# Gather index on ScalarE's queue, xs ahead of the convolution weights, and v/o low parts in turn: a fused embedding, attention and feed-forward kernel on eight cores

## The chip, the cores and the metric

The kernel runs on all 8 cores of one Trainium2 chip, one row of the batch on each core, with no traffic between them. The metric is the device time in microseconds of the slowest core, as the median of several runs.

## What is computed

Each core takes 512 token ids and computes, all in float32:

```python
x  = emb[ids] * sqrt(128) + positions            # 512 x 128
x  = x.T                                         # 128 channels x 512 positions
xc = conv1d(x padded by 2 on the left, conv_w, 3 taps) + conv_b
y0 = concat([x,  einsum(softmax(x,  axis=channels), spos0)])
y1 = concat([xc, einsum(softmax(xc, axis=channels), spos1)])
h  = concat([y0, y1])                            # 512 x 512, four groups of 128 rows
h  = h + attention(layernorm(h))                 # causal, one head, width 512; it adds its own input again
h  = h + ffn(layernorm(h))                       # weights and activations rounded to int8 steps
```

The attention normalises its input once more, multiplies it by q, k, v and output weights (512 x 512 each), and works on its 512 rows.

## The kernel before

One program, written by hand for five engines: each engine has its list of instructions in order, and semaphores tie the lists together. All 512 rows of a core are in SBUF throughout, as four tiles of 128 partitions.

A float32 product is made of three matmuls on parts of a number: a high part (the value rounded by a copy to the type that TensorE takes) and a low part (the value minus its high part). A product is then high by high, high by low, low by high. So each weight chunk needs, after its load, a copy for the high part and a subtraction for the low part. The product of the q and k weights (`acc`, chunks 0 to 3 of 128 rows, function `qk_terms`) and of the v and output weights (`vo_bank`, function `vo_chunk`) depend on no token, and are computed ahead of and between the token work.

The start runs like this. SP's queue issues the halves of the q/k weights one by one, then positions, convolution weights, bias and `spos`. It then waits for the third of four gathers (`sp.wait_ge(gathered[2], 16)`) and issues the last q/k chunk and four chunks of 512 KB with v and output weights side by side. `idx` (2 KB) is the second issue on SP's queue; ScalarE's queue issues the first k half. POOL makes constants, waits for `idx`, and issues four indirect DMAs that gather `xs` from the embedding table.

VectorE makes low parts and part of the high parts. Its list for this stage is written out at the end of its block: the q/k parts of chunks 0 to 2, the convolution parts, `tok_xs` (scale and position, then the row maximum for the first softmax), `tok_x_lo`, the first softmax, chunk 3, the `spos` parts, the first selection, the maximum of the convolution, and then the o low parts between the statistics of h and the second softmax. A wait on `gather_issued` keeps the first q low part behind the first gather's issue.

ScalarE makes the other high parts and takes results out of PSUM: `tok_x` (x_hi), the exponentials of the first softmax, the convolution (`tok_conv`), the selection, then the first two v/o chunks, the exponentials of the second softmax, `tok_ext`, the last two v/o chunks, and so on.

POOL, after the gathers, computes `h[:, 0, :]` as x_hi + x_lo (`tok_h`), the q low part of chunk 3 (`wq_late_lo_part`), the four v low parts (`wvo_lo_part`, each as soon as the high parts of its chunk are there), and then the constants of the layer norms (`ln_constants`), on which the normalised z and its transposition on TensorE (`z_t`) wait.

TensorE runs the q/k terms of chunks 0 to 2, transposes xs (`tok_x`), the convolution, the selection, chunk 3, `tok_ext(0)`, `qk_last`, then all v/o terms of output tiles 0 and 1, chunk by chunk, and those of tiles 2 and 3 with the transpositions of z between them. From there it is attention and the feed-forward part, which the change doesn't touch.

Of the kernel before, what the change touches and what calls it, by code (L numbers as in the profile page):

```python
# [50 lines left out]
def cols(i, n=1):  # L51
    return slice(i * P, (i + n) * P)
# [6 lines left out]
def program(nc, x_idx, emb, pos, conv_w, conv_b, spos, wqk, wvo, gamma, beta, ffn_w, ffn_b, out):  # L59
    with ExitStack() as ctx:  # L60
# [8 lines left out]
        issued = sb("issued", [P, 1])  # L69
# [98 lines left out]
        q1_loaded = sem("q1_loaded")  # L168
        qk_loaded = [sem(f"qk_loaded{c}") for c in range(NT)]
# [8 lines left out]
        gather_issued = sem("gather_issued")  # L178
# [3 lines left out]
        wq_late_lo_ready = sem("wq_late_lo_ready")  # L182
# [86 lines left out]
        @block.sync  # L269
        def _(sp):  # L270
            def pair(dst, src, c, loaded):
                sp.dma_start(dst[:, c, :, :], src[c * P:(c + 1) * P, :, :]).then_inc(loaded[c], 16)

            sp.dma_start(raw_qk[:, 0, 0, :], wqk[0:P, 0, :]).then_inc(q0_loaded, 16)
            sp.dma_start(idx[:, :], x_idx).then_inc(idx_loaded, 16)
            sp.dma_start(raw_qk[:, 1, 0, :], wqk[P:2 * P, 0, :]).then_inc(q1_loaded, 16)
            sp.dma_start(raw_qk[:, 1, 1, :], wqk[P:2 * P, 1, :]).then_inc(qk_loaded[1], 16)
            for a in range(2):
                sp.dma_start(raw_qk[:, 2, a, :], wqk[2 * P:3 * P, a, :]).then_inc(qk_loaded[2], 16)
# [24 lines left out]
        def _(pool):  # L304
# [24 lines left out]
            def wq_late_lo_part(c):  # L329

                pool.wait_ge(wqk_hi_ready, c + 1)
                pool.tensor_tensor(wqk_lo[:, c, 0, :], raw_qk[:, c, 0, :], wqk_hi[:, c, 0, :].bitcast(F32),
                                   ALU.subtract).then_inc(wq_late_lo_ready, 1)

            def tok_h():

                pool.wait_ge(x_lo_ready, 1)
                pool.tensor_tensor(h[:, 0, :], x_hi[:, PAD:].bitcast(F32), x_lo[:, PAD:].bitcast(F32), ALU.add)\
                    .then_inc(h_ready[0], 1)

            def wvo_lo_part(c, a):

                pool.wait_ge(wvo_hi_ready, c + 1)
                pool.tensor_tensor(wvo_lo[:, c, a, :], raw_vo[:, c, a, :], wvo_hi[:, c, a, :].bitcast(F32),  # L344
                                   ALU.subtract).then_inc(wvo_lo_ready, 1)
# [79 lines left out]
            wvo_lo_part(1, 0)  # L425
            wvo_lo_part(2, 0)
            wvo_lo_part(3, 0)
# [25 lines left out]
        def _(act):  # L453
# [3 lines left out]
            def weight_hi(raw, hi, c, loaded, ready):  # L457
                act.wait_ge(loaded[c], 2 * 16 if loaded is qk_loaded and c == 2 else 16)
# [184 lines left out]
        def _(pe):  # L643
# [32 lines left out]
            def tok_conv():  # L676
                pe.wait_ge(small_split, 4)
                pe.wait_ge(x_hi_ready, 1)
                for n, w in enumerate((conv_hi, conv_lo, conv_hi)):
                    if n == 2:  # L680
# [21 lines left out]

            def qk_terms(c, terms):

                for n in terms:
# [7 lines left out]
                    if n == 0 and c != 2:  # L713
                        pe.wait_ge(wk_hi_ready, (1, 2, 2, 3)[c])
# [4 lines left out]
            def qk_last(tiles):  # L719

                c = NT - 1
                pe.wait_ge(wq_late_lo_ready, 1)
# [4 lines left out]
            def vo_chunk(pair, c):  # L727

                if pair == 0:
                    pe.wait_ge(wvo_hi_ready, c + 1)  # L730
                tiles = (2 * pair, 2 * pair + 1)
                order = [(n, j) for n in range(3) for j in tiles]
                if c == NT - 1:
                    order.sort(key=lambda nj: nj[1])
                for k, (n, j) in enumerate(order):
                    l, r = ((wvo_hi, wvo_hi), (wvo_hi, wvo_lo), (wvo_lo, wvo_hi))[n]
                    if pair == 0 and n == 1:
                        pe.wait_ge(wo_lo_ready, c + 1)
                    if pair == 0 and n == 2:
                        pe.wait_ge(wvo_lo_ready, c + 1)  # L740
                    if pair == 1 and c == 0 and n == 0:
# [131 lines left out]
            qk_terms(2, (2,))  # L873
            tok_conv()
            tok_sel(0)
# [10 lines left out]
            vo_chunk(1, 0)  # L886
            z_t(0)
            vo_chunk(1, 1)
            z_t(1)
            vo_chunk(1, 2)  # L890
            z_t(2)
            vo_chunk(1, 3)
# [35 lines left out]
        def _(dve):  # L928
# [26 lines left out]
            def wk_lo_part(c):  # L955
                dve.wait_ge(*((wqk_hi_ready, 3) if c == 2 else (wk_hi_ready, (1, 2, 2, 3)[c])))
# [9 lines left out]

            def tok_xs():
# [6 lines left out]
                dve.wait_ge(xs_ready, NT)  # L974
                dve.tensor_reduce(nmx[:, 0, :], xs[:, :, :], AX_X, ALU.max, negate=True).then_inc(tok_max, 1)
# [214 lines left out]
            dve.wait_ge(gather_issued, 1)  # L1190
# [15 lines left out]
            wo_lo_part(0)  # L1206
            h_statistics(1, 0)
            h_means(1, 0)
            h_statistics(2, 2)
# [132 lines left out]
```

## Time and profile before

| | us |
|---|---|
| median of three runs | 91.55 (91.45 to 92.09) |
| profiled execution, device time | 90.51 |
| its span, slowest core (core 7) | 88.7 |
| spans of all cores | 87.1 to 88.7 |
| TensorE matmul busy | 80.7 (91%) |
| VectorE busy | 65.9 (74%) |
| ScalarE busy | 42.4 (48%) |
| POOL busy | 46.2 (52%) |

Spans are from the first to the last instruction on a core; the device time holds some 1.8 us more. Busy times are sums over the whole span and say nothing of one stage; ends of matmuls are modelled, and a matmul's shown duration overlaps the next one's start.

### The profile page before, as it was taken

How to read it: one execution, taken by the hardware profiler on the slowest of the kernel's cores; microseconds unless marked ns; L12 is line 12 of the kernel's file. 1: busy time of each engine (PE TensorE's matmuls, PEld its weight loads, DVE VectorE, ACT ScalarE, POOL GpSimd, SP SyncE). 2: the span in 40 equal slices, each digit the busy share in tenths (PEclk: the TensorE clock that was granted, in tenths of full speed). 3: DMA queues.
4: the chain of work that ended last, by engine and by line, in shares of the span. 5: the costliest groups of instructions: out<-in, count | busy, mean ns of one | idle time of the engine just before them, and what ended most of it. 6: DMA issues, size and time to landing. Idle time of an engine off the chain costs nothing.

```text
span 88.7 us, 1328 instructions; the slowest of 8 cores (87.1 to 88.7 us)
## 1 busy us (share of the span) xinstructions
PE 80.7 (91%) x452; PEld 64.7 (73%) x452; DVE 65.9 (74%) x127; ACT 42.4 (48%) x93; POOL 46.2 (52%) x73
## 2 busy tenths in 40 slices
PE   5999698999999799999999999999999999998710
PEld 5974575758876478887799989889999867854500
DVE  0243739589999978999999399889657737889860
ACT  4212040857899527976092202341368548558200
POOL 5057800138739878869600800069963602677860
PEclk9999999999999999999999999999999999999998
DMA  1997942999997200000000000000000000030035
GB/s 36 296 131 213 313 106 39 292 231 273 317 335 210 87 0 4 0 0 7 7 0 0 0 0 0 0 0 7 0 0 0 0 0 0 0 118 0 0 144 211
DMA packets 4502, 7.49 MB, mean 84 GB/s; under 512 B 976, under 2 KB 2000, under 8 KB 4496
## 3 DMA queue, kind: packets, MB, share of 16 engines
q1 hardware_dynamic: 3936, 6.63, 27.1%
q10 hardware_dynamic: 432, 0.52, 1.6%
q0 software_dynamic: 128, 0.26, 1.3%
q8 instruction: 3, 0.05, 0.2%
q14 instruction: 3, 0.02, 0.1%
HBM read 6.36 MB, written 1.05 MB: 84 GB/s over the span
## 4 chain that ended last, share of the span: by engine, by line
PE 58%; DMA 18%; ACT 6%; POOL 5%; issue 5%; DVE 2%; SPq 1%; DVEq 0%; POOLq 0%
PE acc L648 13%; PE acc L766 13%; DMA raw_vo<-in_wvo 9%; PE acc L743 6%; DMA xs<-in_emb,idx 6%; PE tr L792 6%; DMA idx<-in_x_idx 4%; PE acc L863 3%; PE tok L792 3%; POOL wvo_lo L344 3%; PE acc L819 3%; PE acc L811 3%; PE acc L812 3%; ACT wvo_hi L455 2%; POOL xs L323 2%
## 5 line engine op out<-in xcount | busy, mean ns | idle before, releaser
L455 ACT ACTIVATE wqk_hi<-acc 128x512 fp32r<-128x512 f32 x8 | 4.8, 598 | 12.8 <-PE acc L766 6.4
L648 PE MATMUL acc<-zt_hi,qk_hi 128*128 128x256 f32 x32 | 9.1, 285 | 0.0
L648 PE MATMUL acc<-zt_hi,qk_lo 128*128 128x256 f32 x32 | 9.0, 280 | 0.0
L648 PE MATMUL acc<-zt_lo,qk_hi 128*128 128x256 f32 x32 | 9.0, 280 | 0.0
L930 DVE TENSOR_TENSOR wqk_lo<-acc,wqk_hi 128x512 fp32r<-128x512 f32 x8 | 5.4, 680 | 2.9 <-ACT wqk_hi L455 2.8
L344 POOL TENSOR_TENSOR wvo_lo<-raw_vo,wvo_hi 128x512 fp32r<-128x512 f32 x4 | 6.1, 1531 | 2.1 <-ACT wvo_hi L455 2.1
L930 DVE TENSOR_TENSOR wqk_lo<-raw_qk,wqk_hi 128x512 fp32r<-128x512 f32 x7 | 4.7, 690 | 3.2 <-ACT wqk_hi L455 1.6
L323 POOL DMA_INDIRECT xs<-in_emb,idx x4 | 4.8, 1206 | 3.8 <-DMA idx<-in_x_idx 3.1
L384 POOL TENSOR_SCALAR raw_qk<-raw_qk 128x512 f32<-128x512 f32 x4 | 3.1, 774 | 7.1 <-issue 7.1
L510 ACT ACTIVATE zt<-tok,bet,gam 128x128 f32<-128x128 f32 x16 | 6.0, 470 | 1.2 <-PE tok L755 1.2
L455 ACT ACTIVATE wqk_hi<-raw_qk 128x512 fp32r<-128x512 f32 (+1 forms) x4 | 2.9, 737 | 7.7 <-DMA raw_qk<-in_wqk 7.7
L766 PE MATMUL acc<-vo_hi,zt_hi 128*128 128x512 f32 x16 | 6.4, 402 | 0.0
L766 PE MATMUL acc<-vo_hi,zt_lo 128*128 128x512 f32 x16 | 6.3, 395 | 0.0
L766 PE MATMUL acc<-vo_lo,zt_hi 128*128 128x512 f32 x16 | 6.3, 394 | 0.0
L716 PE MATMUL acc<-wqk_hi 128*128 128x512 f32 x16 | 5.3, 460 | 0.9 <-DVE wqk_hi L953 0.9
L648 PEld LDWEIGHTS acc<-zt_lo,qk_hi 128*128 128x128 f32 x32 | 6.0, 188 | 0.0
L648 PEld LDWEIGHTS acc<-zt_hi,qk_hi 128*128 128x128 f32 x32 | 6.0, 188 | 0.0
L648 PEld LDWEIGHTS acc<-zt_hi,qk_lo 128*128 128x128 f32 x32 | 6.0, 188 | 0.0
L393 POOL TENSOR_SCALAR fsm<-fsm 128x1 f32<-128x1 f32 x4 | 1.0, 252 | 8.4 <-ACT h L546 8.0
L404 POOL TENSOR_TENSOR raw_qk<-raw_qk,fb_bc 128x512 f32<-128x512 f32 x4 | 5.1, 1282 | 0.4 <-DVE raw_vo L1073 0.4
L379 POOL PARTITION_ALL_REDUCE ws_bc<-ex x1 | 2.0, 1954 | 5.7 <-issue 5.7
L716 PEld LDWEIGHTS acc<-wqk_hi 128*128 128x128 f32 x16 | 3.2, 221 | 2.3 <-issue 1.3
(187 smaller groups left out, 247.7 us busy)
## 6 DMA issues: line engine op xcount, KB each, us to landing
raw_vo<-in_wvo SPq DMA_DIRECT2D x4, 512.0 KB, 9.0
raw_qk<-in_wqk SPq DMA_DIRECT2D x5, 256.0 KB, 6.3
raw_qk<-in_ffn_w SPq DMA_DIRECT2D x1, 1024.0 KB, 8.3
out<-raw_vo SPq DMA_DIRECT2D x3, 256.0 KB, 2.1
raw_qk<-in_wqk SPq DMA_DIRECT2D x1, 512.0 KB, 5.1
raw_qk<-in_wqk ACTq DMA_DIRECT2D x1, 256.0 KB, 3.5
pos_sb<-in_pos SPq DMA_DIRECT2D x1, 256.0 KB, 8.6
fb_bc<-in_ffn_b SPq DMA_DIRECT2D x1, 256.0 KB, 8.5
```

The costliest lines, as they stand in the source:

```text
L323: pool.indirect_dma_start(xs[:, j, :], None, emb, bass.IndirectOffsetOnAxis(ap=idx[:, j:j + 1].bitcast(U32), axis=0)).then_inc(gathered[j] ...
L344: pool.tensor_tensor(wvo_lo[:, c, a, :], raw_vo[:, c, a, :], wvo_hi[:, c, a, :].bitcast(F32), ALU.subtract).then_inc(wvo_lo_ready, 1)
L384: pool.tensor_scalar(raw_f[:, c, :], raw_f[:, c, :], 1.0, ROUND, ALU.mult, ALU.add)\
L404: pool.tensor_tensor(h2b[:, i, :], h2[:, i, :], fb_bc[:, :], ALU.add).then_inc(h2b_ready, 1)
L455: return act.activation(dst, src, ACT.Copy, **kw)
L510: ins = act.activation(zt[:, i % 2, c, :], z_bank[i % 2][:, cols(c)], ACT.Identity, bias=bet[:, c:c + 1], scale=gam[:, c:c + 1])
L648: ins = pe.matmul(out_ap, l, r, start=(n == 0), stop=(n == len(terms) - 1))
L716: pe.matmul(acc[j][:, :], l[:, c, 0, cols(j)], r[:, c, 1, :], start=(c == 0 and n == 0), stop=False)
L743: ins = pe.matmul(vo_bank[j][:, :], l[:, c, 0, cols(j)], r[:, c, 1, :], start=(c == 0 and n == 0), stop=(c == NT - 1 and n == 2))
L766: ins = pe.matmul(acc[i % 2][:, :], l[:, c, cols(i)], r[:, c, :], start=(c == 0 and n == 0), stop=(c == NT - 1 and n == 2))
L792: pe.matmul(s_bank[i][:, 0:w], l[:, c, cols(i)], r[:, c, 0:w], start=(c == 0 and t == 0), stop=False)
L930: return dve.tensor_tensor(dst, full, hi.bitcast(F32), ALU.subtract)
```

## The change

- `idx` is asked for first on ScalarE's queue, ahead of the first k half; SP's queue no longer has it.
- Chunk 2 of the q/k weights gets a semaphore for each half; ScalarE copies the q half and the k half by themselves, and VectorE takes the q low part ahead of the k low part.
- The wait on `gather_issued`, with the memset that released it, is gone: VectorE's first q low part runs at once.
- VectorE's list: `tok_xs` and the row maximum (`tok_x_max`) come ahead of the convolution parts; the `spos` parts and the statistics of h tile 0 come ahead of the maximum of the convolution; the q low part of chunk 3 is VectorE's; `tok_sel_lo(1)` comes ahead of the last o low part, the first two `qk_lo` parts ahead of two means.
- `h[:, 0, :]` is copied by ScalarE straight from PSUM.
- POOL, after the gathers, makes only the four v low parts, each after VectorE's o low part of the same chunk.
- TensorE: three of four third-term matmuls of chunk 2 run ahead of the convolution and one after it, the convolution's first three matmuls wait only for the high weights, and the v/o terms of tiles 0 and 1 are issued term by term with the chunks interleaved.

```diff
@@ SP
             sp.dma_start(raw_qk[:, 0, 0, :], wqk[0:P, 0, :]).then_inc(q0_loaded, 16)
-            sp.dma_start(idx[:, :], x_idx).then_inc(idx_loaded, 16)
             sp.dma_start(raw_qk[:, 1, 0, :], wqk[P:2 * P, 0, :]).then_inc(q1_loaded, 16)
...
-            sp.wait_ge(wq_late_lo_ready, 1)
+            sp.wait_ge(wq_lo_ready, NT)
@@ POOL
-                    if j == 0:
-                        pool.memset(issued[:, :], 0.0).then_inc(gather_issued, 1)
...
+            def wv_lo_part(c):
+                pool.wait_ge(wo_lo_ready, c + 1)
+                pool.tensor_tensor(wvo_lo[:, c, 0, :], raw_vo[:, c, 0, :], wvo_hi[:, c, 0, :].bitcast(F32),
                                    ALU.subtract).then_inc(wvo_lo_ready, 1)
...
-            pool.wait_ge(xs_ready, NT)
-            tok_h()
-            wq_late_lo_part(3)
-            wvo_lo_part(0, 0)
...
+            for c in range(NT):
+                wv_lo_part(c)
@@ ScalarE
+            def wk2_hi():
+                act.wait_ge(qk_loaded[2], 16)
+                copy(wqk_hi[:, 2, 1, :], raw_qk[:, 2, 1, :]).then_inc(wk2_hi_ready, 1)
...
+            def tok_h():
+                copy(h[:, 0, :], x_bank[:, :]).then_inc(h_ready[0], 1)
...
+            act.dma_start(idx[:, :], x_idx).then_inc(idx_loaded, 16)
             act.dma_start(raw_qk[:, 0, 1, :], wqk[0:P, 1, :]).then_inc(qk_loaded[0], 16)
             wq_hi(0, q0_loaded)
             wq_hi(1, q1_loaded)
-            weight_hi(raw_qk, wqk_hi, 2, qk_loaded, wqk_hi_ready)
+            wq_hi(2, q2_loaded)
+            wk2_hi()
             tok_x()
             tok_exp_rows(0, xs)
+            act.wait_ge(x_lo_ready, 1)
+            tok_h()
             act.wait_ge(conv_loaded, 3 * 16)
             tok_conv()
@@ TensorE
             tok_x()
-            qk_terms(2, (2,))
+            qk_third(2, range(NT - 1))
             tok_conv()
+            qk_third(2, (NT - 1,))
             tok_sel(0)
...
             qk_last(QK_ORDER)
-            vo_chunk(0, 0)
-            vo_chunk(0, 1)
+            vo_first(0, 0)
+            vo_first(0, 1)
+            vo_first(1, 0)
+            vo_first(0, 2)
+            vo_first(1, 1)
             tok_sel(1)
-            vo_chunk(0, 2)
-            vo_chunk(0, 3)
+            vo_first(1, 2)
+            vo_first(2, 0)
+            vo_first(2, 1)
+            vo_first(3, 0)
+            vo_first(2, 2)
             tok_ext(1)
+            vo_first(3, 1)
+            vo_first(3, 2)
@@ VectorE
             wk_lo_part(0)
-            dve.wait_ge(gather_issued, 1)
             wq_lo_part(0)
             wk_hi(1)
             wk_lo_part(1)
             wq_lo_part(1)
+            wq_lo_part(2)
             wk_lo_part(2)
-            wq_lo_part(2)
+            tok_xs()
+            tok_x_max()
             conv_parts()
-            tok_xs()
             tok_x_lo()
+            spos_parts()
             tok_softmax(0)
+            h_statistics(1, 0)
             wk_hi(3)
             wk_lo_part(3)
-            spos_parts()
+            wq_lo_part(3)
             tok_sel_lo(0)
+            wo_lo_part(0)
             tok_conv_max()
-            wo_lo_part(0)
-            h_statistics(1, 0)
+            h_statistics(2, 2)
             h_means(1, 0)
-            h_statistics(2, 2)
             wo_lo_part(1)
             tok_softmax(1)
             wo_lo_part(2)
             h_statistics(3, 1)
+            tok_sel_lo(1)
             wo_lo_part(3)
-            tok_sel_lo(1)
+            qk_lo_part(0)
+            qk_lo_part(1)
             h_means(3, 1)
             h_means(3, 2)
-            qk_lo_part(0)
-            qk_lo_part(1)
             normalise(0)
```

## Rows read from the trace of the kernel before

**Rows 1.** The page's 40 slices: busy tenths of TensorE, mean share of DMA engines.

```profile
PE   5999698999999799999999999999999999998710
...
DMA  1997942999997200000000000000000000030035
```

**Rows 2.** Waits up to 31 us: engine, line, releaser, total us, times, longest.

```profile
PE acc L716 <- DVE wqk_hi L953: 0.9, 1, 0.9
```

**Rows 3.** Chain of work that ended last: start us, us, what.

```profile
1.16 3.25 DMA idx<-in_x_idx
...
8.63 4.97 DMA xs<-in_emb,idx
...
31.92 1.39 PE acc L743 x6
```

**Rows 4.** Time line, 14 to 34 us: start, us, engine, line, operation, tiles [idle before].

```profile
14.97 0.84 PE L665 MATMUL tr<-ident,xs 128*128 128x128 f32 x4 [0.37 <-DVE xs L972]
...
15.85 0.60 ACT L455 ACTIVATE x_hi<-tr 128x512 fp32r<-128x512 f32 x1 [3.42 <-PE tr L665]
...
17.79 0.19 ACT L469 ACTIVATION_READ_ACCUMULATOR tok<-xs,nmx 128x1 f32 x1
...
21.38 0.68 DVE L979 TENSOR_REDUCE nmx<-tok 128x4 f32<-128x512 f32 x1
...
22.54 1.06 ACT L455 ACTIVATE wvo_hi<-raw_vo 128x1024 fp32r<-128x1024 f32 x1 [0.85 <-DMA raw_vo<-in_wvo]
...
23.50 0.32 ACT L469 ACTIVATE tok<-tok,nmx 128x128 f32<-128x128 f32 x1
...
23.68 1.30 POOL L344 TENSOR_TENSOR wvo_lo<-raw_vo,wvo_hi 128x512 fp32r<-128x512 f32 x1 [0.62 <-ACT wvo_hi L455]
...
25.35 2.02 ACT L455 ACTIVATE wvo_hi<-raw_vo 128x1024 fp32r<-128x1024 f32 x2
...
26.50 3.49 POOL L344 TENSOR_TENSOR wvo_lo<-raw_vo,wvo_hi 128x512 fp32r<-128x512 f32 x2 [1.53 <-ACT wvo_hi L455]
...
27.67 1.18 DVE L930 TENSOR_TENSOR wvo_lo<-raw_vo,wvo_hi 128x512 fp32r<-128x512 f32 x1
...
33.09 0.70 POOL L360 TENSOR_TENSOR ln<-ln,minus_half 128x2 f32<-128x2 f32 x1
```

**Rows 5.** Time line, 31 to 46 us: the second transposition of z.

```profile
34.98 0.60 PE L755 MATMUL tok<-ident,z 128*128 128x128 f32 x4
```

**Rows 6.** Time line, 0 to 14 us.

```profile
0.73 0.40 ACTq L578 DMA_DIRECT2D raw_qk<-in_wqk  x1
...
1.63 0.43 SPq L276 DMA_DIRECT2D raw_qk<-in_wqk  x1
...
6.84 0.69 DVE L930 TENSOR_TENSOR wqk_lo<-raw_qk,wqk_hi 128x512 fp32r<-128x512 f32 x1 [1.43 <-POOL issued L327]
...
6.98 1.38 POOL L323 DMA_INDIRECT xs<-in_emb,idx  x1 [0.17 <-issue]
...
8.63 1.00 POOL L323 DMA_INDIRECT xs<-in_emb,idx  x1 [0.27 <-issue]
...
9.08 0.43 DVE L953 CAST wqk_hi<-raw_qk 128x512 fp32r<-128x512 f32 x1 [1.54 <-DMA raw_qk<-in_wqk]
```

**Rows 7.** DMA issues: tensors, queue, count, KB each, median us from issue to landing.

```profile
raw_qk<-in_wqk ACTq DMA_DIRECT2D x1, 256.0 KB, 3.5
...
out<-raw_vo ACTq DMA_DIRECT2D x2, 128.0 KB, 2.2
```

**Rows 8.** Tile xs up to 30 us: duration min/median/max ns, starts; issue to landing.

```profile
L323 POOL DMA_INDIRECT xs<-in_emb,idx x4: 999/1225/1377, 5.4 to 9.9; - x4
...
DMA to landing us min/median/max: 3.9/5.7/7.6
```

**Rows 9.** Time line of TensorE, 4 to 32 us.

```profile
13.52 1.08 PE L716 MATMUL acc<-wqk_lo,wqk_hi 128*128 128x512 f32 x4
```

**Rows 10.** Chain that ended last on core 4, 8 to 16 us.

```profile
11.47 3.37 DMA xs<-in_emb,idx
```

More of the change, by code:

```diff
@@ L68, in program @@
         idx = sb("idx", [P, NT], I32)
-        issued = sb("issued", [P, 1])
         pos_sb = sb("pos_sb", [P, NT, E])
@@ L168, in program @@
         q1_loaded = sem("q1_loaded")
+        q2_loaded = sem("q2_loaded")
         qk_loaded = [sem(f"qk_loaded{c}") for c in range(NT)]
@@ L177, in program @@
         wk_hi_ready = sem("wk_hi_ready")
-        gather_issued = sem("gather_issued")
+        wk2_hi_ready = sem("wk2_hi_ready")
         wqk_hi_ready = sem("wqk_hi_ready")
@@ L181, in program @@
         wq_lo_ready = sem("wq_lo_ready")
-        wq_late_lo_ready = sem("wq_late_lo_ready")
         wvo_hi_ready = sem("wvo_hi_ready")
@@ L274, in _ @@
             sp.dma_start(raw_qk[:, 0, 0, :], wqk[0:P, 0, :]).then_inc(q0_loaded, 16)
-            sp.dma_start(idx[:, :], x_idx).then_inc(idx_loaded, 16)
             sp.dma_start(raw_qk[:, 1, 0, :], wqk[P:2 * P, 0, :]).then_inc(q1_loaded, 16)
             sp.dma_start(raw_qk[:, 1, 1, :], wqk[P:2 * P, 1, :]).then_inc(qk_loaded[1], 16)
-            for a in range(2):
-                sp.dma_start(raw_qk[:, 2, a, :], wqk[2 * P:3 * P, a, :]).then_inc(qk_loaded[2], 16)
+            sp.dma_start(raw_qk[:, 2, 0, :], wqk[2 * P:3 * P, 0, :]).then_inc(q2_loaded, 16)
+            sp.dma_start(raw_qk[:, 2, 1, :], wqk[2 * P:3 * P, 1, :]).then_inc(qk_loaded[2], 16)
             sp.dma_start(pos_sb[:, :, :], pos.rearrange("(j p) e -> p j e", p=P)).then_inc(pos_loaded, 16)
@@ L325, in gather @@
                         bass.IndirectOffsetOnAxis(ap=idx[:, j:j + 1].bitcast(U32), axis=0)).then_inc(gathered[j], 16)
-                    if j == 0:
-                        pool.memset(issued[:, :], 0.0).then_inc(gather_issued, 1)
[L329 to L344, printed above, removed]
+            def wv_lo_part(c):
+                pool.wait_ge(wo_lo_ready, c + 1)
+                pool.tensor_tensor(wvo_lo[:, c, 0, :], raw_vo[:, c, 0, :], wvo_hi[:, c, 0, :].bitcast(F32),
                                    ALU.subtract).then_inc(wvo_lo_ready, 1)
@@ L457, in weight_hi @@
             def weight_hi(raw, hi, c, loaded, ready):
-                act.wait_ge(loaded[c], 2 * 16 if loaded is qk_loaded and c == 2 else 16)
+                act.wait_ge(loaded[c], 16)
                 copy(hi[:, c, :, :], raw[:, c, :, :]).then_inc(ready, 1)
@@ L676, in tok_conv @@
             def tok_conv():
-                pe.wait_ge(small_split, 4)
+                pe.wait_ge(small_split, 3)
                 pe.wait_ge(x_hi_ready, 1)
                 for n, w in enumerate((conv_hi, conv_lo, conv_hi)):
+                    if n == 1:
+                        pe.wait_ge(small_split, 4)
                     if n == 2:
@@ L701, in tok_conv_t, with qk_third @@
                 ins.then_inc(conv_t_ps, 1)
+            def qk_third(c, tiles):
+                pe.wait_ge(wq_lo_ready, c + 1)
+                for j in tiles:
+                    pe.matmul(acc[j][:, :], wqk_lo[:, c, 0, cols(j)], wqk_hi[:, c, 1, :], start=False, stop=False)
             def qk_terms(c, terms):
@@ L712, in qk_terms @@
                         pe.wait_ge(wq_lo_ready, c + 1)
-                    if n == 0 and c != 2:
-                        pe.wait_ge(wk_hi_ready, (1, 2, 2, 3)[c])
+                    if n == 0:
+                        pe.wait_ge(*((wk2_hi_ready, 1) if c == 2 else (wk_hi_ready, (1, 2, 2, 3)[c])))
                     for j in range(NT):
@@ L721, in qk_last @@
                 c = NT - 1
-                pe.wait_ge(wq_late_lo_ready, 1)
+                pe.wait_ge(wq_lo_ready, NT)
                 for j in tiles:
@@ L725, in qk_last, with vo_first, vo_chunk @@
                       .then_inc(qk_ps, 1)
[L727 to L731, printed above, removed]
+            def vo_first(c, term):
+                pe.wait_ge(*((wvo_hi_ready, c + 1), (wo_lo_ready, c + 1), (wvo_lo_ready, c + 1))[term])
+                l, r = ((wvo_hi, wvo_hi), (wvo_hi, wvo_lo), (wvo_lo, wvo_hi))[term]
+                for j in range(2):
+                    ins = pe.matmul(vo_bank[j][:, :], l[:, c, 0, cols(j)], r[:, c, 1, :],
+                                    start=(c == 0 and term == 0), stop=(c == NT - 1 and term == 2))
+                    if c == NT - 1 and term == 2:
+                        ins.then_inc(vo_ps, 1)
+            def vo_chunk(c):
+                tiles = (2, 3)
                 order = [(n, j) for n in range(3) for j in tiles]
-                if c == NT - 1:
+                if c in (0, NT - 1):
                     order.sort(key=lambda nj: nj[1])
@@ L736, in vo_chunk @@
                     l, r = ((wvo_hi, wvo_hi), (wvo_hi, wvo_lo), (wvo_lo, wvo_hi))[n]
[L737 to L741, printed above, removed]
+                    if c == 0 and n == 0:
                         pe.wait_ge(qk_lo_ready, QK_ORDER.index(j) + 1)
@@ L879, in _ @@
             qk_last(QK_ORDER)
-            vo_chunk(0, 0)
-            vo_chunk(0, 1)
-            tok_sel(1)
-            vo_chunk(0, 2)
-            vo_chunk(0, 3)
+            vo_first(0, 0)
[3 more added lines that the diff above has]
+            vo_first(1, 1)
+            tok_sel(1)
+            vo_first(1, 2)
[3 more added lines that the diff above has]
+            vo_first(2, 2)
             tok_ext(1)
-            vo_chunk(1, 0)
+            vo_first(3, 1)
+            vo_first(3, 2)
+            vo_chunk(0)
             z_t(0)
-            vo_chunk(1, 1)
+            vo_chunk(1)
             z_t(1)
-            vo_chunk(1, 2)
+            vo_chunk(2)
             z_t(2)
-            vo_chunk(1, 3)
+            vo_chunk(3)
             v_tile(0)
@@ L955, in wk_lo_part @@
             def wk_lo_part(c):
-                dve.wait_ge(*((wqk_hi_ready, 3) if c == 2 else (wk_hi_ready, (1, 2, 2, 3)[c])))
+                dve.wait_ge(*((wk2_hi_ready, 1) if c == 2 else (wk_hi_ready, (1, 2, 2, 3)[c])))
                 sub(wqk_lo[:, c, 1, :], raw_qk[:, c, 1, :], wqk_hi[:, c, 1, :]).then_inc(wk_lo_ready, 1)
@@ L965, in wo_lo_part, with tok_x_max @@
                 sub(wvo_lo[:, c, 1, :], raw_vo[:, c, 1, :], wvo_hi[:, c, 1, :]).then_inc(wo_lo_ready, 1)
+            def tok_x_max():
+                dve.wait_ge(xs_ready, NT)
+                dve.tensor_reduce(nmx[:, 0, :], xs[:, :, :], AX_X, ALU.max, negate=True).then_inc(tok_max, 1)
             def tok_xs():
```

5 lines of the change are left out of this document (removed).

## Prediction, made before the changed kernel ran

> **What bounds the kernel now.** I read the page's slices first, then the waits up to 31 us, the chain of work that ended last, and the time line of the first 36 us. The slices [rows 1] show TensorE at nine tenths from the 15th slice (31 us) to the 36th (80 us): from there the end is set by TensorE's own matmuls, and no part of the change removes one. All the change can do is bring that busy stretch forward. Ahead of it TensorE waits for transfers and for operands. The longest such wait on TensorE up to 31 us is 0.9, for the k half of chunk 1 [rows 2]. The chain [rows 3] says what set the start of the busy stretch: the transfer of idx, the gather of xs (the third landed at 8.63 + 4.97 = 13.60), then (SP issues the last weights only when it has) the transfer of the second v/o chunk, its ScalarE copy (22.54 to 23.60, behind a wait of 0.85 for that transfer), and behind the copy, on the same engine, the exponentials of the convolution half, from 23.50 [rows 4]. From there ScalarE and POOL run almost without a gap to the last v low part, which ends at 26.50 + 3.49 = 29.99 [rows 4]; the layer-norm constants follow it on POOL.
>
> The first point from which TensorE runs through to 80 us is the second transposition of z, at 34.98 [rows 5]. It starts 34.98 - 23.50 = 11.48 us after the exponentials. So I work out two things: when the exponentials start after the change, and how long it then is to that transposition.
>
> **The gather and the DMA queues.** idx is now the first issue on ScalarE's queue, at 0.73 [rows 6], no longer the second on SP's at 1.16; it landed 3.25 us after that, at 4.41 [rows 3]. The shift has two bounds. The 256 KB k half, first on ScalarE's queue before, needed 3.5 us [rows 7], so idx lands by 0.73 + 3.5 = 4.2, a gain of 0.2. The 128 KB stores on that queue need 2.2 [rows 7], which gives 2.9, a gain of 1.5. I take 3.4, a gain of 1.0, as 2 KB is nearer to the small end. The k half itself is issued one issue (0.43 [rows 6]) later, and its copy too; what hides this is that TensorE, once through chunk 0, waits for the k half of chunk 1 until 9.08 [rows 2, 6]. The third gather then ends near 8.6 instead of 8.63 + 1.00 = 9.63.
>
> That isn't when it lands. The four gathers are issued over 4.5 us (5.4 to 9.9), yet land 7.6 us after issue for the first and 3.9 for the last [rows 8]: at 13.0 and 13.8. The DMA engines are at 0.7 to 0.9 in slices 2 to 5 (to 11 us) and at 0.4 in the sixth [rows 1]. I read this as gathers that stand behind loads of SP on the engines that are furthest behind. An earlier issue alone then moves little. What does move is SP's queue: with idx gone, every later issue comes up by 1.63 - 1.16 = 0.47 [rows 3, 6]. Bounds for the landing of the third gather: 0 (the engines were the limit throughout) and 1.0 + 0.47 (both shifts in full). I take 0.45. Then SP issues the last weights 0.45 earlier, and the copy of the second v/o chunk starts at 22.09; it takes 1.06, the exponentials follow 0.96 behind its start [rows 4], at 23.05.
>
> The guard is gone that kept VectorE's first q low part behind the first gather. A gather with such a subtraction beside it took 1.38, one with VectorE idle at its start 1.00 [rows 6]: 0.38 for an overlap, once or twice. It comes off the 1.0 above, so it stays within the bounds. The q low part itself, 1.4 us earlier, gains nothing, since its matmuls end long before 9.08.
>
> The Trainium skill, "SBUF — State Buffer", section "Who interferes with whom", speaks against taking that guard away: a GpSimd-issued DMA can't have its descriptors written while VectorE holds the shared port pair. [...]
>
> **VectorE's order to the exponentials.** Their other operand is the row maximum of the convolution. The k half of chunk 1 landed at 9.05 (the copy starts at 9.08 [rows 6]); TensorE is then busy with chunks 1 and 2 until 13.52 + 1.08 = 14.60 by the modelled end [rows 9], some 14.3 without the overlap of that end with the next start. Before, xs came behind the split of the convolution weights and the first transposition was at 14.97 [rows 4]; now xs comes first, and the transposition follows the matmuls directly, at 14.3. x_hi came 0.88 behind it, the end of the first exponentials (17.98) 2.13 behind that [rows 4]: now 15.2 and 17.3. Then VectorE runs in a row: softmax 0.9 (a product as long as a subtraction, a short reciprocal), statistics 0.68, a copy of 0.43, four subtractions of 0.69 (k, q, selection, o) and the maximum, 0.68 [rows 4, 6], 5.45 together: 22.75. That is ready before 23.05, by 0.3 only. The q low part of chunk 3 (moved here from POOL), the spos split and the first statistics (both now ahead of the maximum) are hidden by the v/o transfer as long as it lands after 21.7.
>
> The copy of x into h moves from POOL to ScalarE (0.6, like x_hi) between the first exponentials and the convolution copy; it is done by 17.9, before the convolution's matmuls end. The split of weight chunk 2 gives some 0.4 (behind the k half a copy of one half, 0.6, in place of both, 1.06 as for v/o [rows 4]), which lies under chunk 1's matmuls. The three third-term matmuls put ahead of the convolution fill the time of the x_hi copy.
>
> **v/o in turn.** POOL's v low part of a chunk now waits for VectorE's o low part of it, and POOL has no other subtraction. From the exponentials (0): the third v/o copy 1.85 to 2.92 (25.35 and half of 2.02 [rows 4]); o low part to 3.6; v low part at 1.30 (as the second one took; the last two took 3.49 together [rows 4]) to 5.0; meanwhile the selection's high part (4.35) and low part (5.05); the last o low part to 5.75; the last v low part to 7.1. Before, that end stood at 29.99 - 23.50 = 6.5. From it the constants of the second group take POOL until 33.09 + 0.70 = 33.79, that is 3.8; normalisation and hand-over 0.6: 7.1 + 4.4 = 11.5, against 11.48. TensorE arrives there first: two matmuls (a third of 1.39), six (1.39 [rows 3]), a transposition (0.60 [rows 5]) and six, 3.8 after the last v low part, and waits 0.6 where it waited for nothing. So the interleaved v/o matmuls save TensorE time that POOL's chain takes back: 0.0.
>
> **Sum.** 0.45 from the transfers, 0.0 from the rest. The profiled execution took 90.51 (span 88.70 and 1.81 around it), so 90.06; the median shown is 91.55, 1.04 above, so I forecast 91.1.
>
> **The rivals.**
> *The gather lands earlier by both shifts.* For it: the last of core 4's gathers landed only 3.37 after its issue [rows 10], so there the issue was the limit. Against it: 7.6 for the first one on core 7. Then the transfer is off the path and VectorE's row decides: 22.75 by full durations, perhaps 0.5 less where they overlap. A gain of 0.75 to 1.25: some 90.5, 90.3 at the least.
> A rule of the Trainium skill stands beside it, "DMA: Bandwidth & Descriptors", section "Queues, rings and completion order": an engine goes round the queues that have work, packet by packet, so that gathers wouldn't stand behind SP's backlog. The first gather's 7.6 us [rows 8] doesn't look like that.
> *Nothing moves*, and "unguarded" as its worst form: the gather lands with the backlog as before, 91.5. Unguarded: the copy and two subtractions of chunk 0, 0.43 + 0.69 + 0.69 = 1.8 [rows 6], now lie beside the first gather. If they hold it up in full, the issue is 1.8 - 1.0 = 0.8 later than before; with half of that hidden by the backlog, 91.9. The 0.38 above speaks against the full price.
> *Slower: POOL's chain.* The order in turn puts four subtractions in a row behind the third v/o copy, 0.69 + 1.30 + 0.69 + 1.30. The last two v low parts took 3.49 together and the o low part beside them 1.18 [rows 4]. If they stay that slow, their sum is 0.69 + 1.75 + 1.18 + 1.75 = 5.4, not 4.0: 1.4 later, less 0.45, 92.5. For it: those durations. Against it: VectorE's work meanwhile (maximum, selection, softmax) reads PSUM, and the slow ones overlapped each other, which the order now forbids. It decides once the last v low part ends more than 7.5 us after the exponentials' start.
>
> **How the numbers follow.** The forecast 50% (90.7 to 91.5 for shifts of 0 to 0.9), the early gather 25%, no movement 14%, the slow chain 11%. The range reaches to the cases on both sides, 90.2 to 92.1, and leaves out the far ends of the first and last. Over 1% (0.92 us, about what a measurement of this kernel can tell from no change) faster: most of the early gather and the tail of the forecast, 0.27; slower: the slow chain and little else, 0.11; within 1%: 0.62.
>
> **What would show it.** Right: idx landed by 3.4, gathers still together near 13, exponentials of the convolution near 23.0 behind the second v/o copy, v low parts of 1.30, a TensorE wait of some 0.6 ahead of the second transposition of z, and from there as before. Wrong: the gathers landing near 12 (early gather), subtractions of 1.2 and 1.75 in the v/o stage (slow chain), or a TensorE gap behind 35 us that wasn't there.

## The result: slower, and where the profile after puts it

The changed kernel took 94.06 us (median of four runs, 93.75 to 94.51), the kernel before beside it 91.5 (90.98 to 92.09): a ratio of 1.035 with an interval of 1.030 to 1.041. The forecast was 91.1 with a range up to 92.1, so the time lies outside it, on the side that had the smallest chance. Some executions in the experiments further down ran 1.5 to 9% longer than the others of their kernel, the longest of them with cores of one die at a lower granted clock; the ratios leave these out, the medians do not.

The profiled execution took 94.51, 4.00 more than that of before. Core 2 is now the slowest, with a span of 92.7 (the cores have 89.2 to 92.7, where they had 87.1 to 88.7). The slices of its page answer to [rows 1]:

```profile
PE   5900999999999999899999999999999999998720
...
PEclk9998556999999999999999999999999999999995
DMA  0996944999329700000000000000000000020036
```

TensorE's third and fourth slices (4.6 to 9.3 us), 9 and 9 before, are 0 and 0. Behind that gap the granted clock falls to 5 and 6 tenths, up to 16 us. The page lists TensorE as busy there, but busy at half speed. The waits up to 40 us say what the gap waited for; before, the largest such wait of TensorE was 0.9 [rows 2]:

```profile
DVE wqk_hi L965 <- DMA raw_qk<-in_wqk: 6.0, 1, 6.0
...
PE acc L715 <- ACT wqk_hi L434: 4.4, 1, 4.4
```

The time line of the same core, first the issues, then the stretch where TensorE starts:

```profile
0.73 0.40 ACTq L565 DMA_DIRECT2D idx<-in_x_idx  x1
...
1.16 0.46 ACTq L566 DMA_DIRECT2D raw_qk<-in_wqk  x1
1.17 0.42 SPq L274 DMA_DIRECT2D raw_qk<-in_wqk  x1
...
8.55 0.63 ACT L434 ACTIVATE wqk_hi<-raw_qk 128x512 fp32r<-128x512 f32 x1 [2.90 <-DMA raw_qk<-in_wqk]
8.72 0.43 DVE L965 CAST wqk_hi<-raw_qk 128x512 fp32r<-128x512 f32 x1 [6.04 <-DMA raw_qk<-in_wqk]
...
9.30 2.04 PE L715 MATMUL acc<-wqk_hi 128*128 128x512 f32 x4 [4.44 <-ACT wqk_hi L434]
```

Of the first k half, VectorE makes the high part as soon as it lands: at 8.72. The copy of ScalarE at 8.55 is that of the *second* q half, issued by SP at 1.17. The first matmul needs the copies of the first halves, so it is the one of 8.72 that it waits for; the profile names ScalarE because its copy ended last, by 0.03. In the kernel before, the k half of chunk 0 was there at 4.24 on core 7, and the first matmul ran at 4.83. Across the eight cores the k half landed at 4.24 to 5.33 before and at 6.35 to 8.70 after.

From issue to landing, in the page's DMA issues, it needed 7.5 us where it had needed 3.5 [rows 7], and `idx`, 2 KB, needed 4.4:

```profile
raw_qk<-in_wqk ACTq DMA_DIRECT2D x1, 256.0 KB, 7.5
...
idx<-in_x_idx ACTq DMA_DIRECT2D x1, 2.0 KB, 4.4
```

The table of stretches has busy times, then TensorE's granted clock, the DMA engines' share and GB/s:

```profile
0.00:5.00 5.00, 3.81 (x34) 3.54 (x34) 0.53 (x3) 1.28 (x1) 1.26 (x13) 1.00 0.56 116
5.00:9.00 4.00, 0.00 (x0) 0.00 (x0) 0.28 (x1) 1.08 (x2) 2.26 (x3) 0.95 0.78 170
...
10.00:12.00 2.00, 2.00 (x7) 1.52 (x6) 1.97 (x4) 1.26 (x2) 1.02 (x1) 0.50 1.05 340
...
14.00:16.00 2.00, 2.00 (x7) 1.52 (x7) 1.67 (x4) 0.00 (x0) 0.00 (x0) 0.64 0.40 100
16.00:20.00 4.00, 4.00 (x22) 3.30 (x21) 0.00 (x0) 0.00 (x0) 0.00 (x0) 1.00 1.08 282
```

TensorE ran no matmul from 5 to 9 us; after that its granted clock was 0.50, the 1.2 GHz level, and back at 1.00 (2.4 GHz) from 16 us. Four matmuls took 2.04 there and 1.08 before [rows 9].

The column of the granted clock has to be read with care: it can show 1.00 where the matmuls ran at half speed. Core 0 of the same execution:

```profile
10.00:12.00 2.00, 2.00 (x6) 1.57 (x5) 1.99 (x4) 1.27 (x2) 1.21 (x2) 1.00 0.99 319
```

It has 6 matmuls of 512 columns in 2 us, about as many as core 2 at 0.50 (7), and they start 0.43 us apart; further down is a stretch with 11, 0.23 apart. By these distances q/k matmuls ran at half speed on all eight cores of the changed kernel, for 3 to 6 us.

The chain of work that ended last (start, us, what) shows that everything behind it merely comes later; [rows 3 to 5] answer to it:

```profile
1.17 7.36 DMA raw_qk<-in_wqk
8.55 0.64 ACT wqk_hi L434
9.30 10.42 PE acc L715 x32
19.71 0.45 PE tr L656 x4
...
27.65 1.24 ACT tok L453 x7
...
33.16 1.30 POOL wvo_lo L328
...
38.28 0.56 DVE z L1023
38.88 0.66 PE tok L758 x4
```

`idx`, the gather and the v/o transfers, which led before, are gone from it. The second transposition of z stands at 38.88, 3.90 behind 34.98 [rows 5]: of the 4.00 us lost, all but 0.1 is lost ahead of the point that the prediction took for its sum.

### The profile page after: what moved, and what is told of

It reads as the page before. It is cut to its first block, busy times and chain, and to the rows that moved or that the text cites. A ratio compares the mean times of both kernels' runs of the same rounds, so it can differ in the third digit from the quotient of the medians.

```text
span 92.7 us, 1326 instructions; the slowest of 8 cores (89.2 to 92.7 us)
## 1 busy us (share of the span) xinstructions
PE 81.5 (88%) x451; PEld 66.7 (72%) x452; DVE 63.9 (69%) x128; ACT 43.0 (46%) x95; POOL 41.5 (45%) x70
## 4 chain that ended last, share of the span: by engine, by line
PE 62%; DVE 8%; DMA 8%; ACT 7%; POOL 6%; issue 4%; SPq 0%; DVEq 0%; POOLq 0%
PE acc L639 12%; PE acc L769 12%; PE acc L715 11%; DMA raw_qk<-in_wqk 8%; PE tr L795 5%; ACT tok L453 3%; PE acc L746 3%; PE tok L795 3%; PE acc L866 3%; POOL wvo_lo L328 3%; PE acc L822 3%; PE acc L814 3%; PE acc L815 2%; PE tok L758 2%; DVE wqk_lo L942 1%
## 5 line engine op out<-in xcount | busy, mean ns | idle before, releaser
L328 POOL TENSOR_TENSOR wvo_lo<-raw_vo,wvo_hi 128x512 fp32r<-128x512 f32 x4 | 5.2, 1296 | 18.0 <-DVE wvo_lo L942 18.0
L715 PE MATMUL acc<-wqk_hi 128*128 128x512 f32 x16 | 5.8, 496 | 4.4 <-ACT wqk_hi L434 4.4
L715 PEld LDWEIGHTS acc<-wqk_hi 128*128 128x128 f32 x16 | 3.8, 249 | 5.6 <-ACT wqk_hi L434 4.7
L321 POOL DMA_INDIRECT xs<-in_emb,idx x4 | 4.2, 1062 | 4.8 <-DMA idx<-in_x_idx 3.8
L434 ACT ACTIVATE wqk_hi<-raw_qk 128x512 fp32r<-128x512 f32 x5 | 3.1, 629 | 5.9 <-DMA raw_qk<-in_wqk 5.8
L368 POOL TENSOR_SCALAR raw_qk<-raw_qk 128x512 f32<-128x512 f32 x4 | 2.5, 616 | 7.5 <-DVE raw_qk L1198 7.5
L965 DVE CAST wqk_hi<-raw_qk 128x512 fp32r<-128x512 f32 x3 | 1.3, 418 | 6.0 <-DMA raw_qk<-in_wqk 6.0
L715 PE MATMUL acc<-wqk_lo,wqk_hi 128*128 128x512 f32 x16 | 5.1, 451 | 0.0
```

Source lines behind the costliest of these rows:

```text
L321: pool.indirect_dma_start(xs[:, j, :], None, emb, bass.IndirectOffsetOnAxis(ap=idx[:, j:j + 1].bitcast(U32), axis=0)).then_inc(gathered[j] ...
L328: pool.tensor_tensor(wvo_lo[:, c, 0, :], raw_vo[:, c, 0, :], wvo_hi[:, c, 0, :].bitcast(F32), ALU.subtract).then_inc(wvo_lo_ready, 1)
L434: return act.activation(dst, src, ACT.Copy, **kw)
L715: pe.matmul(acc[j][:, :], l[:, c, 0, cols(j)], r[:, c, 1, :], start=(c == 0 and n == 0), stop=False)
```

## The experiments

Ratios are to the kernel before, run on the same chip in the same batch. That kernel had medians of 90.80, 91.36 and 91.68 us in the three batches of these runs, so times of different batches can't be set side by side; ratios can.

**Which part costs the time.** First `idx` back on SP's queue, the rest as in the change:

```diff
@@ SP, behind the first q half
+            sp.dma_start(idx[:, :], x_idx).then_inc(idx_loaded, 16)
@@ ScalarE
-            act.dma_start(idx[:, :], x_idx).then_inc(idx_loaded, 16)
```

> The changed kernel with idx as the second issue on SP's queue again; the rest of the change stays. Theory K (the first k half, now behind idx on ScalarE's queue, lands some 3 us late and holds up TensorE's first matmul): the k half lands by 4.2 to 5.3 us again, the first q/k matmul starts near 4.8 to 5.7, and the time is 90.8 to 92, about that of the kernel before. Rival R (the new order on VectorE and POOL costs the time): it stays at 93.5 to 94.5.

Measured: 91.41, ratio 1.0085 (1.0037 to 1.0133). The k half landed at 4.21 to 5.47, the first matmul came at 4.81 to 6.07. Core 2, time line:

```profile
5.50 0.43 DVE L965 CAST wqk_hi<-raw_qk 128x512 fp32r<-128x512 f32 x1 [2.81 <-DMA raw_qk<-in_wqk]
...
6.25 0.63 ACT L435 ACTIVATE wqk_hi<-raw_qk 128x512 fp32r<-128x512 f32 x1 [0.42 <-DMA raw_qk<-in_wqk]
```

VectorE's copy of the k half is again ahead of ScalarE's of the second q half. Then the other way round, the kernel before with nothing but that move:

```diff
@@ SP
-            sp.dma_start(idx[:, :], x_idx).then_inc(idx_loaded, 16)
@@ ScalarE, ahead of the first k half
+            act.dma_start(idx[:, :], x_idx).then_inc(idx_loaded, 16)
```

> The kernel before with one edit: idx first on ScalarE's queue, ahead of the first k half. Theory K: the k half lands at 6.3 to 8.7 us, the first q/k matmul starts at 7 to 9.3, and the time is 93.3 to 94.6. Rival R: 91 to 92.

Measured: 93.07, ratio 1.0244 (1.0164 to 1.0324), the k half at 5.89 to 8.01. Core 2, with the order of the two copies turned round as in the change:

```profile
7.25 0.63 ACT L454 ACTIVATE wqk_hi<-raw_qk 128x512 fp32r<-128x512 f32 x1 [1.63 <-DMA raw_qk<-in_wqk]
7.61 0.43 DVE L953 CAST wqk_hi<-raw_qk 128x512 fp32r<-128x512 f32 x1 [4.92 <-DMA raw_qk<-in_wqk]
```

So one line of the change, the place of `idx`, makes some 2.5% of the 3.5%; the rest of the change together about 0.85% (0.4 to 1.3).

**Why the k half is late.** Four arrangements of the first issues. First the k half ahead of `idx` on ScalarE's queue:

```diff
@@ ScalarE
-            act.dma_start(idx[:, :], x_idx).then_inc(idx_loaded, 16)
             act.dma_start(raw_qk[:, 0, 1, :], wqk[0:P, 1, :]).then_inc(qk_loaded[0], 16)
+            act.dma_start(idx[:, :], x_idx).then_inc(idx_loaded, 16)
```

> The changed kernel with the two issues on ScalarE's queue exchanged: k half first, idx second. Theory K: k half by 4.2 to 5.3, idx behind it by 4.5 to 5.6, time 90.8 to 92. Rival R: 93.5 to 94.5.

Measured: 93.25, ratio 1.0196 (1.0081 to 1.0311): above what was expected. The k half was early (4.17 to 5.80), but `idx` was not: 5.92 to 7.25, where from the second place on SP's queue it had landed at 4.42 to 5.56. On the slowest core, in its chain:

```profile
1.16 6.08 DMA idx<-in_x_idx
...
12.61 4.18 DMA xs<-in_emb,idx
```

Now the gather is the bound there: its last quarter landed at 16.79. Next, `idx` on SP's queue, and a transfer of 16 bytes in one piece, read by nothing, ahead of the k half:

```diff
@@ SP, behind the first q half
+            sp.dma_start(idx[:, :], x_idx).then_inc(idx_loaded, 16)
@@ ScalarE
-            act.dma_start(idx[:, :], x_idx).then_inc(idx_loaded, 16)
+            act.dma_start(one_sb[:, :], x_idx[0:1, :]).then_inc(one_loaded, 16)
             act.dma_start(raw_qk[:, 0, 1, :], ...)
```

> As the run with idx back on SP's queue, but with another transfer ahead of the k half on ScalarE's queue: 16 bytes to one partition, a single piece in place of the 128 of idx. So the k half is again issued one issue later. Theory K1 (it is the 128 small pieces of idx, in turn with SP's large ones, that the k half waits for): the k half lands by 4.6 to 5.7, 91 to 92.3. Theory K2 (the later issue alone loses the place among SP's loads): the k half lands at 6.3 to 8.7, 93.3 to 94.6.

Measured: 92.36, ratio 1.0126 (1.0033 to 1.022), the k half at 4.40 to 6.75, between the two theories: a later issue goes with up to 2.3 us by itself (core 5, 4.42 before and 6.75 here), and the change costs more than that. Two things differ: a single piece stands ahead of the k half and not 128, and SP issued the second q half at 1.63 here, at 1.17 in the change, where `idx` had left SP's queue. Hence the next run: the change with a 16-byte transfer as SP's second issue, which puts the second q half back to 1.55 to 1.64 while `idx` with its 128 pieces stays ahead of the k half.

```diff
@@ SP, behind the first q half
+            sp.dma_start(one_sb[:, :], x_idx[0:1, :]).then_inc(one_loaded, 16)
```

> The change as it is, with one more transfer of 16 bytes in one piece as SP's second issue (nothing reads it), so that the second q half is again issued near 1.6 us and not at 1.17, beside the k half at 1.16. In the change and in the run with idx alone moved, the k half landed 0.1 to 0.9 us behind the second q half on every core; with the 16-byte transfer ahead of it and the second q half at 1.6 it landed 0.6 to 3 us ahead of the second q half. Theory S (the k half lost its place to the second q half, which moved up when idx left SP's queue): it lands at 4.4 to 6.8 us, ahead of the second q half on every core, the first q/k matmul is at 5.0 to 7.3, and the time is 1.0 to 1.6% over the kernel before. Theory P (the 128 pieces of idx ahead of it on its own queue hold it up): it still lands at 5.9 to 8.7, behind or beside the second q half, the first matmul is at 6.5 to 9.3, and the time is 2.5 to 3.5% over the kernel before.

Measured: 92.81, ratio 1.0128 (1.0065 to 1.019). The k half landed ahead of the second q half on every core, by 0.7 to 1.4 us, at 4.75 to 7.44; core 2:

```profile
7.12 0.43 DVE L969 CAST wqk_hi<-raw_qk 128x512 fp32r<-128x512 f32 x1 [4.44 <-DMA raw_qk<-in_wqk]
...
8.29 0.63 ACT L437 ACTIVATE wqk_hi<-raw_qk 128x512 fp32r<-128x512 f32 x1 [3.37 <-DMA raw_qk<-in_wqk]
```

Theory S holds for the order and the time, less so for the landings and the first matmul, which came at 5.34 to 8.04 (their late ends are 0.6 and 0.7 above its bounds): adding a transfer made the kernel faster. The k half's own issue came 0.43 later and the second q half's 0.46 earlier, so the two 256 KB halves met, and the one that TensorE's start waits for landed last. The order is not the whole of it. The late landings here, 6.86 to 7.44, are those of cores 1, 2, 5 and 7, whose DMA engines moved 141 to 147 GB/s up to 9 us; on the other four they moved 162 to 168, and the k half landed at 4.75 to 5.24. The changed kernel splits in the same way: 140 to 145 GB/s and landings at 7.09 to 8.70 on cores 0, 2, 5 and 6, 182 to 185 and 6.35 to 6.60 on the others, where the kernel before has 171 to 183 on every core. So the later issue and the lost place go with 1.0 to 2.4 us at a full rate, and with 2.4 to 3.7 where the rate is low as well. Why the rate is low on some cores stays open. Last, `idx` alone on ScalarE's queue, and the k half second on SP's:

```diff
@@ SP, behind the first q half
+            sp.dma_start(raw_qk[:, 0, 1, :], wqk[0:P, 1, :]).then_inc(qk_loaded[0], 16)
@@ ScalarE
-            act.dma_start(raw_qk[:, 0, 1, :], wqk[0:P, 1, :]).then_inc(qk_loaded[0], 16)
```

> The changed kernel with the first k half as the second issue on SP's queue; idx is alone on ScalarE's queue. Theory K (the loss is what stands ahead of the k half on its queue): k half by 4.7 to 5.7, idx by 4.0 to 5.2, gathers where they were (third landed at 12.7 to 13.9), 90.8 to 92.0. If idx so early makes the gathers land early after all: third gather by 12.2, 90 to 90.8.

Measured: 92.22, ratio 1.0131 (1.0082 to 1.018), a little above the expected end. The k half landed at 4.47 to 7.23, on three cores later than the 5.7 expected, so what stood ahead of it on ScalarE's queue isn't all that held it up; `idx`, alone on its queue, landed at 3.80 to 5.02. It bought nothing: on core 2 it was there at 3.96 and the first gather was issued at 4.9, yet the third landed at 13.45. Over the cores the third lands at 12.70 to 13.67, in the kernel before at 12.66 to 13.60.

**What the clock takes.** The change with more of the warm-up matmuls on constants that TensorE starts with:

```diff
-WARM_UPS = 34
+WARM_UPS = 64
```

> The changed kernel with 64 warm-up matmuls in place of 34, so that TensorE is busy to about 7.9 us while the k half is on its way. Theory C (part of the loss is TensorE's clock, which falls to its half after the idle time): the granted clock stays at 1.0, or falls for a shorter time; from the first q/k matmul to the transposition of xs it is 7.5 to 8.9 us on every core (8.9 to 10.25 in the changed kernel), and the time falls by 0.5 to 1.5 against the changed kernel, to 92.5 to 93.5. If the late k half alone is the loss: 93.8 to 94.5.

Measured: 92.89, ratio 1.016 (1.0082 to 1.0237). The k half was as late as in the change (6.16 to 8.08). Core 2, stretches:

```profile
5.00:8.60 3.60, 1.16 (x21) 0.98 (x18) 0.46 (x2) 1.20 (x2) 2.23 (x2) 1.00 0.89 187
8.60:10.00 1.40, 1.32 (x6) 1.13 (x7) 1.40 (x3) 0.00 (x0) 1.10 (x2) 1.00 0.93 274
10.00:12.00 2.00, 2.00 (x11) 1.65 (x10) 1.97 (x4) 1.27 (x2) 1.02 (x2) 1.00 0.93 301
```

With some warm-ups still running behind 5 us, the clock stayed at 1.00, and the q/k matmuls start 0.23 apart. From the first q/k matmul to the transposition of xs it took 7.36 on this core (8.68 to 16.04); in the change 10.25 (9.30 to 19.55). So 2.9 us of the change's delay on core 2 are the 1.2 GHz level. Over the cores this stretch is 7.35 to 7.38 with the longer warm-up and 8.88 to 10.25 in the change, so every core loses 1.5 to 2.9 us by the clock. In time it is about half of the loss (1.035 to 1.016; the interval of the second puts it between a third and three quarters). Such a stretch isn't new with the change: on core 6 of the kernel before, the q/k matmuls start 0.43 apart up to 10 us.

**What the rest of the change does.** The version with `idx` back, and the v low parts of POOL no longer behind VectorE's o low parts:

```diff
@@ POOL, wv_lo_part(c)
-                pool.wait_ge(wo_lo_ready, c + 1)
+                pool.wait_ge(wvo_hi_ready, c + 1)
```

> The run with idx back on SP's queue, and POOL's v low parts waiting for the high parts of their chunk again instead of for VectorE's o low part. Theory T (the order in turn is what costs the rest): the last v low part ends 6.0 to 6.7 us after the start of the convolution's exponentials (7.05 to 7.6 with idx back and the order in turn), the second transposition of z starts 10.5 to 11.2 after them in place of 11.5 to 12.05, and the time falls by 0.3 to 1.0 against the run with idx back, to 90.3 to 91.1. Theory V (VectorE's longer row ahead of the exponentials costs the rest): no more than 0.3 less than with idx back.

Measured: 90.57, ratio 0.9945 (0.9912 to 0.9977): 0.55% faster than the kernel before. Core 0, time line:

```profile
24.29 0.32 ACT L454 ACTIVATE tok<-tok,nmx 128x128 f32<-128x128 f32 x1
...
27.29 3.06 POOL L329 TENSOR_TENSOR wvo_lo<-raw_vo,wvo_hi 128x512 fp32r<-128x512 f32 x2 [1.03 <-ACT wvo_hi L435]
...
35.29 0.66 PE L758 MATMUL tok<-ident,z 128*128 128x128 f32 x4
```

The last two v low parts run back to back and end 6.06 behind the exponentials' start; the transposition of z stands at +11.00. Over the cores it is 11.00 to 11.25, with the order in turn 11.48 to 12.06. That is about 0.5 us of the 1.3 by which the two ratios differ (0.5 to 2.0 by the ends of their intervals); one profile of each doesn't show where the rest lies. In these two executions the exponentials start later without the order (23.12 in the mean of the cores, 22.59 with it), so that the transposition of z comes at 34.22 in both: the gain in time is measured, its path only in part.

Then VectorE's row was cut: the q low part of chunk 3, the first o low part and the first statistics behind the maximum of the convolution.

```diff
@@ VectorE, on the version above
-            h_statistics(1, 0)
             wk_hi(3)
             wk_lo_part(3)
-            wq_lo_part(3)
             tok_sel_lo(0)
-            wo_lo_part(0)
             tok_conv_max()
+            wq_lo_part(3)
+            wo_lo_part(0)
+            h_statistics(1, 0)
```

> As the run with v low parts not in turn, and on VectorE the q low part of chunk 3, the first o low part and the first statistics behind the row maximum of the convolution instead of ahead of it. Theory V: the exponentials start 5.8 to 6.5 us after the transposition of xs, in place of 7.85, on cores where the v/o transfer does not bound them, and the time falls by 0.2 to 0.8 against the run not in turn. Theory D (the v/o transfer bounds the slowest core anyway): within 0.2 of it.

Measured: 91.67, ratio 1.0051 (1.0018 to 1.0084): slower than the version that it started from. Theory V missed: the exponentials start 7.29 to 9.95 behind the transposition of xs, not 5.8 to 6.5. Where it is 7.3, ScalarE runs without a gap from the copy of the convolution to them (18.76 to 22.24 on core 6), so its own list is the next bound. On the slowest core:

```profile
21.32 2.99 POOL L329 TENSOR_TENSOR wvo_lo<-raw_vo,wvo_hi 128x512 fp32r<-128x512 f32 x2 [9.64 <-ACT wvo_hi L435]
21.53 1.64 DVE L942 TENSOR_TENSOR wqk_lo<-raw_qk,wqk_hi 128x512 fp32r<-128x512 f32 x1
...
23.09 1.77 DVE L942 TENSOR_TENSOR wvo_lo<-raw_vo,wvo_hi 128x512 fp32r<-128x512 f32 x1
...
27.43 0.73 PE L731 MATMUL tr<-wvo_lo,wvo_hi 128*128 128x512 f32 x2 [0.85 <-DVE wvo_lo L942]
```

The moved subtractions now lie beside POOL's v low parts and take 1.64 and 1.77 in place of 0.69; TensorE waits for them. The maximum comes earlier, what it was moved past comes later still.

Last, the wait on `gather_issued` put back, on the version with the v low parts not in turn:

```diff
@@ POOL, gather(), behind the first gather
+                    if j == 0:
+                        pool.memset(issued[:, :], 0.0).then_inc(gather_issued, 1)
@@ VectorE
             wk_lo_part(0)
+            dve.wait_ge(gather_issued, 1)
             wq_lo_part(0)
```

> The version with idx back on SP's queue and the v low parts not behind the o low parts (0.55% faster than the kernel before), with the wait put back that keeps VectorE's first q low part behind the first gather's issue. Theory F (the wait's removal is free either way): the first gather takes 1.29 us again where it took 1.4 to 1.8 with the subtraction beside it, the second 1.37 where it took 0.94, the third gather lands in 12.3 to 14.1 us as before, and the ratio stays within 0.4% of the version without the wait: 0.991 to 0.998. Theory U (unguarded, the first gather's 0.5 us are lost for good): with the wait the transpositions of xs and all behind them come 0.3 to 0.5 us earlier, ratio 0.989 or less. Rival Q (the q low part's 1.4 us are what counts): with the wait the matmuls of chunk 0 end later and the ratio is 1.000 or more.

Measured: 90.99, ratio 0.9913 (0.9878 to 0.9949), the fastest version here, though its interval overlaps that of the one without the wait. The first two gathers on core 2, without the wait:

```profile
6.31 1.78 POOL L322 DMA_INDIRECT xs<-in_emb,idx  x1 [4.02 <-DMA idx<-in_x_idx]
8.39 0.94 POOL L322 DMA_INDIRECT xs<-in_emb,idx  x1 [0.30 <-issue]
```

and with it:

```profile
5.87 1.29 POOL L324 DMA_INDIRECT xs<-in_emb,idx  x1 [3.58 <-DMA idx<-in_x_idx]
...
7.46 1.37 POOL L324 DMA_INDIRECT xs<-in_emb,idx  x1 [0.18 <-issue]
```

The wait moves the overlap from the first gather to the second and saves nothing that these times can tell.

## Why the prediction was wrong, step by step

**The k half: the step that failed.** "The k half itself is issued one issue (0.43 [rows 6]) later, and its copy too; what hides this is that TensorE, once through chunk 0, waits for the k half of chunk 1 until 9.08 [rows 2, 6]." The term was mis-sized: on core 2 the k half's landing went from 5.02 to 8.70, 3.7 us for 0.43 of issue. The prediction had the fact at hand, SP's later issues come up by 0.47, and used it only as a gain; it did not ask which transfer they come up against. The cover was real but too small: with the clock held up, the first matmul came 3.07 later than before on core 2 (8.68 against 5.61) and the transposition of xs 1.60 later (16.04 against 14.44), so TensorE's waits hid about half. And the idle time that the cover could not hide cost a second time, by the clock, which the prediction left out: its rows of TensorE came from core 7, where the first q/k matmul followed the warm-ups at once.

In these runs the halves of chunks 0 and 1 that were issued 0.3 us or more apart landed in the order of their issue, whichever queue they were on. The two that the change issues together (1.16 and 1.17) landed with the k half last on every core, 0.2 to 0.5 us behind. The Trainium skill, "DMA: Bandwidth & Descriptors", section "Issuing engines are not separate DMA queues", says that transfers from any engine run on the same DMA engines, and that issuing from several saves issue time only. The runs agree: `idx` on the other queue was issued 0.43 earlier and landed 0.34 earlier in the mean of the cores (4.63 against 4.97).

**idx and the gathers.** Predicted at 3.4; it landed at 4.01 to 5.23. The gain of 0.34 in the mean lies inside its bounds (0.2 to 1.5) but near the small end, which the k half's row stood for. The choice of the other end, because 2 KB is small, was wrong: `idx` landed 0.16 to 0.20 behind the first q half, issued beside it, on every core, and before 0.16 to 0.27 behind the k half, issued just ahead of it. That the gathers land together near 13 whatever `idx` does was right: the third at 12.84 to 13.91, and 12.70 to 13.67 with the earliest `idx`. The 0.45 that the sum took from it was not there: 13.27 in the mean, 12.98 before. On core 7 the first gather again took 7.6 us to land, as in [rows 8].

**VectorE's row.** Predicted 8.45 from the transposition of xs to the exponentials, measured 7.84 (19.55 to 27.39), and it set them on every core (7.82 to 7.85), in place of the v/o transfer, since the transposition came late.

**v/o in turn.** The steps hit (one term is 0.06 off, with no effect: 25.35 and half of 2.02 put the end of the third copy at 2.86, not 2.92): v low parts of 1.30, the last one ending at 33.16 + 1.30 = 34.46, +7.07 behind the exponentials (predicted 7.1), the second z transposition at +11.49 (11.5), with a wait of TensorE ahead of it (0.6 predicted):

```profile
38.88 0.66 PE L758 MATMUL tok<-ident,z 128*128 128x128 f32 x4 [0.44 <-DVE z L1023]
```

That its net against before is nothing was nearly right too, but nothing is less than it could be: without the order it is +11.0. The 0.0 was a saving on TensorE given back on POOL, and the run that takes the order away gets 0.5 us of it.

**The rivals.** The early gather did not come. By the rule of the Trainium skill, "DMA: Bandwidth & Descriptors", section "Queues, rings and completion order", that an engine goes round its queues packet by packet, gathers would have passed SP's backlog. The 7.6 us above do not show it. "Unguarded" had no occasion in the change itself, where VectorE's subtractions of chunk 0 came behind the first gather (1.29 on every core). With `idx` back it did, and the rival fell: on core 2 the first gather took 1.78 with a subtraction beside it, 0.49 more (the prediction had 0.38), not the 1.8 of being held up in full, and the second gave 0.43 back. The Trainium skill, "SBUF — State Buffer", section "Who interferes with whom", says that a VectorE instruction with two inputs in SBUF contends with a GpSimd instruction that reads SBUF, but also that in its probe a `tensor_tensor` did not stall a DMA. Here the subtraction is a `tensor_tensor`, and the gather's issue beside it took 1.37 to 1.38 instead of 0.94, or 1.78 instead of 1.29; which part of the issue waited, no run shows. POOL's slow chain, the rival on the slower side, did not come either: 7.07 is below its 7.5. The sign was lost to a case that was not among them.

**The sum.** Taken away in turn, from 1.035: the clock (1.016), the move of `idx` (1.0085), the order in turn (0.9945). With `idx` back, and with it the 0.45 that its move was to bring, the prediction's steps give no change, and the run gave 0.85% more. Taking the order away gave more than that back, yet the profiled executions have the second transposition of z at 34.22 in the mean of the cores before, with `idx` back and without the order alike, so where the 0.85% arises stays open.

## What to carry to other kernels

Ahead of moving a small transfer to another queue, list the first issues of all queues by time, before and after, and see which large transfers change places: the one that the first matmul waits for must keep its place. Price an idle gap of TensorE at its start twice, once for the wait and once for the matmuls behind it at the 1.2 GHz level. Where two engines' subtractions overlap, taking turns need not pay: each was faster by itself, the chain was not. And check the granted clock against the distance between the starts of equal matmuls.

## What had not been expected of the hardware

- A 256 KB transfer issued 0.43 later, beside another one, landed 1.0 to 3.7 us later, by core; 2.4 or more where the core's DMA engines moved 140 to 145 GB/s up to 9 us and not 182 to 185.
- `idx` (2 KB) landed at 5.92 to 7.25 from the second place on ScalarE's queue, behind a 256 KB half, and at 4.42 to 5.56 from the second place on SP's, behind one as well. In the first case it landed 0.15 to 0.23 behind the second q half, issued beside it on SP's queue, in the other 0.16 to 0.27 behind the k half. Why a 2 KB transfer lands just behind a large one is open.
- After 4 us without a matmul the granted clock was 0.50 from 9 to 14 us, though TensorE had matmuls without a gap from 9.3 on (core 2).
